# Pacing a side chain under a stream of matmuls: another budget for the steps of a head

**Profiler page.** The page is one execution under the profiler, slowest core; times in us unless marked ns, Lnnn a source line. Parts: engine busy times, 40 slices in busy tenths (PEclk is TensorE's granted clock), DMA queues, the critical chain, the costliest instruction groups (busy, mean ns, idle before and its releaser), DMA issues.

```text
span 2874.4 us, 36550 instructions
## 1 busy us (share of the span) xinstructions
PE 2818.4 (98%) x13018; PEld 2331.4 (81%) x13018; DVE 1846.4 (64%) x3017; ACT 1390.2 (48%) x2408; POOL 1233.3 (43%) x950
## 2 busy tenths in 40 slices
PE   8699999999999999999999999999999999999999
PEld 5488888788888888888788888888888888888888
DVE  8699778867777766556865666655776563333443
ACT  4544555465336633454534553344643473333445
POOL 5256434643463445433554345542455333333333
PEclk9899999999999999999999999999999999999999
DMA  4133332322112311111311131111221122111231
GB/s 150 60 116 99 90 94 78 111 92 93 57 48 68 115 48 50 48 50 48 94 45 48 56 92 45 48 45 52 74 70 57 47 87 63 50 45 44 72 92 57
DMA packets 85573, 201.22 MB, mean 70 GB/s; under 512 B 10312, under 2 KB 27152, under 8 KB 85392
## 3 DMA queue, kind: packets, MB, share of 16 engines
q1 hardware_dynamic: 82256, 190.38, 21.5%
q0 software_dynamic: 2560, 8.39, 1.0%
q10 hardware_dynamic: 576, 0.11, 0.0%
HBM read 190.75 MB, written 8.09 MB: 69 GB/s over the span
## 4 chain that ended last, share of the span: by engine, by line
PE 88%; DVE 7%; issue 2%; ACT 2%; DMA 1%; SPq 0%; DVEq 0%; ACTq 0%
PE bank L557 19%; PE bank L559 19%; PE bank L558 19%; PE ps_out L557 9%; PE ps_out L559 9%; PE ps_out L558 9%; DVE trace L1075 2%; DVE w_lo L1145 2%; DVE trace L1067 1%; PE bank L550 1%; PE bank L631 1%; DVE hid L1169 0%; DMA stat<-mod_rows 0%; ACT L867 0%; PE bank L679 0%
## 5 line engine op out<-in xcount | busy, mean ns | idle before, releaser
L1308 POOL TENSOR_TENSOR hid_lo<-hid,hid_hi 128x512 fp32r<-128x512 f32 x640 | 865.6, 1353 | 1581.2 <-ACT hid_hi L954 1580.9
L557 PE MATMUL bank<-res_lo,w_hi 128*128 128x512 f32 x2432 | 963.3, 396 | 6.2 <-DVE res_lo L1160 3.3
L559 PE MATMUL bank<-res_hi,w_hi 128*128 128x512 f32 x2432 | 953.1, 392 | 0.0
L558 PE MATMUL bank<-res_hi,w_lo 128*128 128x512 f32 x2432 | 951.9, 391 | 0.0
L1169 DVE TENSOR_TENSOR hid<-hid,bank 128x512 f32<-128x512 f32 x576 | 393.3, 683 | 540.8 <-PE bank L559 512.8
L926 ACT ACTIVATE hid<-bank 128x512 f32<-128x512 f32 x576 | 344.0, 597 | 663.9 <-PE bank L559 662.8
L1145 DVE TENSOR_TENSOR w_lo<-w_raw,w_hi 128x768 fp32r<-128x768 f32 (+2 forms) x520 | 513.5, 989 | 177.9 <-ACT w_hi L895 139.6
L895 ACT ACTIVATE w_hi<-w_raw 128x768 fp32r<-128x768 f32 x392 | 331.4, 845 | 540.0 <-PE ps_out L559 513.4
L559 PEld LDWEIGHTS bank<-res_hi,w_hi 128*128 128x128 f32 x2432 | 458.3, 188 | 103.3
L557 PEld LDWEIGHTS bank<-res_lo,w_hi 128*128 128x128 f32 x2432 | 458.8, 189 | 100.5 <-issue 6.7
L558 PEld LDWEIGHTS bank<-res_hi,w_lo 128*128 128x128 f32 x2432 | 459.3, 189 | 86.4
(11 more groups left out here) (179 smaller groups left out, 1624.4 us busy)
## 6 DMA issues: line engine op xcount, KB each, us to landing
w_raw<-in_chunks SPq DMA_DIRECT2D x392, 384.0 KB
w_raw<-in_head_chunks SPq DMA_DIRECT2D x64, 224.0 KB
x_in<-in_xT SPq DMA_DIRECT2D x16, 256.0 KB, 3.6
pre_x<-in_xT SPq DMA_DIRECT2D x14, 256.0 KB, 7.0
soma_rows<-pre_soma SPq DMA_DIRECT2D x14, 256.0 KB, 2.0
soma<-soma_rows SPq DMA_DIRECT2D x14, 256.0 KB, 3.1
out_yT<-acc SPq DMA_DIRECT2D x7, 512.0 KB, 2.8
acc<-in_sidew SPq DMA_DIRECT2D x2, 512.0 KB, 7.1
```

The lines of the kernel that those rows point to most:

```text
L557: mm(out, wh, xl, start=start and i == 0, stop=False, skip_group_check=not lone)
L558: mm(out, wl, xh, start=False, stop=False, skip_group_check=not lone)
L559: last = mm(out, wh, xh, start=False, stop=end, skip_group_check=not lone)
L1308: nc.gpsimd.tensor_tensor(hid_lo[i % DEPTH][:], hid[i % 3][:], f(hid_hi[i % DEPTH][:]), ALU.subtract).then_inc(s_hlo, 1)
```

**Old kernel.**

- measured time: 2875.97 us, median of 3 (2873.36 to 2878.23)
- the profiled execution, its span: 2876.17 us, 2874.4 us
- TensorE matmuls: 2818.4 us busy, 98%
- VectorE: 1846.4 us busy, 64%
- ScalarE: 1390.2 us busy, 48%
- GpSimd: 1233.3 us busy, 43%
- mean granted TensorE clock: 0.993

**Reference program.**

```python
def reference(x, ...):
    x = x + L0(x)   # gates; 16 decaying sums over time; a projection; a layer norm
    x = x + L1(x)   # scores, masked softmax, pooling over the tokens of a sequence
    x = x + L2(x)   # eight experts and a shared one, all of them for every token
    x = x + L3(x)   # a head: gelu layer of width 1024, 192 shared and 64 routed columns
    return x

# L0, its inner part, for d in 0..15 (sequence b):
#   trace_d[t] = alpha_d * trace_d[t-1] + gated[t] * mod_d[t]
#   temporal   = sum_d blend_d * trace_d
# L2, for e in the eight experts and the shared one:
#   out += weight_e[b] * ((silu(h @ Wg_e) * (h @ Wu_e)) @ Wd_e)      (width 1024)
# L3:
#   h = gelu(x @ W1 + b1); out = concat(h @ W2 + b2, h @ We[idx[b]] + be[idx[b]])
```

**Change tried.** The budget of every step of a head becomes 1.1. It was 2.4, since each head step is the first use of its chunk of weights. A trace piece costs 2.1 of credit. No instruction is added or removed; their order on the engines is another.

```diff
 def step_budget(i):
 
+    if STEPS[i][0] == HEAD:
+
+        return 1.1
     return 2.4 if FIRST_USE[STEPS[i][3]] == i else 3.4
```

**Estimate beforehand.** The prediction took TensorE to bound the kernel, with only its idle time and lower clock to win. From 2876 us it took 9 us off at the first two heads and added 2 us for new stops: 2869 us, range 2858 to 2881.

**Effect.** The edit hardly moved the run time (-0.45%).

| | before | after |
|---|---|---|
| measured time, median | 2875.97 us | 2862.79 us (2861.4 to 2864.81) |
| ratio, 95% interval | | 0.9955 (0.9941 to 0.997) |
| span of the profiled execution | 2874.4 us | 2859.6 us |
| TensorE matmuls, busy | 2818.4 us | 2812.2 us |

The change made the kernel 13.2 us faster, 0.45%. In the spans the difference is 14.8 us: TensorE's idle time fell by 8.6 us (from 56.0 to 47.4 us), and the same 13018 matmuls took 6.2 us less, since fewer of them ran at the lower clock (the mean granted clock is 0.993 before and 0.995 after).

What follows compares the result with a forecast made beforehand.

Steps and rivals of the forecast that it cites:

- The step that failed: Head steps with a trace behind nearly every one: VectorE needs 3.3 us, TensorE's matmuls 2.7 us, so TensorE stops.
- Most of the first head's 8 us goes: Window near 500 us: 5.4 us idle plus 3 us of lower clock, most to go; with second head about 9 us.
- A part of the second head's 5 us: Second head's window: 3.2 us idle plus 2 us of lower clock, a part to go; with first head about 9 us.
- The later heads change little: Heads after the first two: the pace is lower there, so little changes; no size given.
- New stops give back 2 us: Expert steps after a head: raised pace brings one or two new stops of a microsecond or two, costing 2 us.
- The rival: Expert steps between first two heads: four or five new stops of 2 to 3 us, 2884 us; slower by over 0.2%: 0.18.

Runs made afterwards that it cites:

- both engines lightened together: Kernel before, order untouched: traces in head steps multiplied and scanned for one half of the channels, their GpSimd additions cut to 128x64; 2867.64 us, ratio 0.9965.

**Why the time fell, and where the prediction was right and wrong.**

The prediction was 2869 us (2858 to 2881), 7 us faster; the kernel became 13.2 us faster, 2862.79 us, inside the range. Direction and range held. One step of the mechanism failed, and two terms of the sum were too small in opposite directions, the gains at the later heads by more; that the total still fell inside the range is in part luck.

**The main cause.** With a trace behind six of the eight steps of the first head, GpSimd had an addition and a low part of the hidden values in nearly each, 2.6 us where TensorE needs 2.7 us, and two gathers besides. It ran without a gap, and VectorE's `w_lo` (the low part of a chunk of weights, a `tensor_tensor` that reads two SBUF tensors, 0.93 us otherwise) took 9.71 us, until 0.8 us after GpSimd's last instruction of the row. The next scan came late, TensorE stopped for 3.66 us, and then worked at the lower clock for a while (the granted clock is 0.97 from 500 to 600 us, 1.00 after the change), its 512-column matmuls taking 0.63 us where they took 0.39 us. The Trainium skill states it in "SBUF — State Buffer", section "Who interferes with whom": a VectorE instruction with both inputs in SBUF contends with a GpSimd instruction that reads SBUF, and whichever issues second is blocked altogether. The trace agrees that the `w_lo` is blocked, and shows it blocked for longer than one GpSimd instruction, over seven in a row; scans and products, whose other input is in PSUM, kept their 677 and 474 ns. The test: cutting only the 13 additions that fell into head steps to an eighth of their size, with the old order and VectorE's work as it was, gave 9.5 us (2867.0 against 2876.5 us); the first head with its eight following steps went from 65.8 to 58.9 us, with the change to 57.0, so this stretch gave 8.8 of the 14.8 us by which the span shrank. The reverse: additions put on GpSimd in the changed kernel, on a tile of their own, in every second step of six heads (24, more than the change had taken away), made it 2875.61 us, no faster than before, with a `w_lo` of 9.21 us and a stop of 3.7 us.

**The step that failed: "VectorE needs 3.3 us where 2.7 us are there, so it falls behind and TensorE stops."** VectorE's sum was a little high (from one low part to the next with a trace between them the trace shows 504.38 to 507.42, 3.0 us), and it was not what made the largest stop. With its trace work in head steps halved, 1.15 us less for each, a `w_lo` still took 10.63 us, and TensorE still stopped for 2.8 us there. The prediction priced a low part at its mean, 1 us, and left GpSimd out; the mean hid one of nearly ten. VectorE's load is the second mechanism, though, at another place: TensorE may not start the head's sum before VectorE has evicted the last expert's. With the trace work halved that stop in the first head fell from 1.83 to 0.86 us. Extra VectorE work in the head steps of the changed kernel, 2 us in every second one, made six such stops of 16.1 us in sum and 2880.3 us of time, with no `w_lo` above 3.6 us.

**Most of the first head's 8 us goes: right.** The stretch gave 8.8 us. With the raised pace but the old credit in head steps it stayed at 65.3 us: this part needs the lighter head steps.

**A part of the second head's 5 us: about right in size, not shown to be by the reason given.** The 32 steps that end with it gave 3.4 us, part of it work that moved to later steps, and the 96 steps behind it 1.6 us, mostly the lower clock that had followed a stop of 2.12 us in its last step. But the raised pace alone, with the old credit in head steps, made the same 128 steps 4.4 us shorter, so what fell where is enough for most of it.

**The later heads change little: wrong, and the largest missing term.** The third head with the steps behind it gave 3.3 us (two stops of 1.07 and 0.94 us), the fourth 3.8 us (stops of 1.96 and 0.81 us). The third is again the head's load: a `w_lo` took 8.44 us there before, and short additions alone took 3.0 us off the stretch. The fourth is not GpSimd's hold: its stops came behind the exponentials of a softmax piece that had fallen between two head steps, with two table loads of 1.28 us on ScalarE. In the traces of all four kernels with the old order these stand there, with stops of 0.81 and 1.94 to 1.96 us; the raised pace alone, with the old credit in head steps, put them three steps ahead of the head and took 4.0 us off it, as the change did. That they are the cause is read from where they stand; they were not moved alone. The kernel with the raised pace alone was 6.3 us faster than before in all, so a good part of the gain outside the first head comes from where pieces happened to fall, and it need not carry over.

**New stops give back 2 us: too low.** In the 56 steps behind the first head's stretch two eviction stops, 1.49 and 0.94 us, came up and the stretch grew by 3.5 us: 2.4 us of it is idle time, none is the clock (granted 1.00), and the rest may be work that moved there. The sixth head got 1.2 us longer, by stops of 0.92 and 1.94 us behind exponentials that now fell into it. The rival, a higher pace that costs more than the heads give, was real in kind; at 4.7 us (3.5 + 1.2) it was a third of the 14.8 us by which the span shrank.

**What stays open.** With both engines lightened together the first head's stretch was 57.9 us, but the whole time, 2867.64 us, was no better than with short additions alone, and a difference of a microsecond lies within its scatter. The profiled execution of that kernel reached the first expert step 4 us later than before; why is open. How the 6.3 us of the raised pace alone would come out under another order was not tried.

**What to carry to other kernels.**

When an elementwise instruction on VectorE is far above its usual duration, look at what GpSimd does meanwhile: in these traces what mattered was whether GpSimd had a gap, and where its instructions added up to nearly the step's length (2.6 of 2.7 us), a `w_lo` was held for as long as the row lasted. Give a background chain its budget per step by the tightest of all engines in that kind of step, and read the longest instance of a group beside its mean. When a schedule changes globally, lay the two traces side by side step by step, since stops that vanish elsewhere can be much of the gain (here an order that differed by its pace alone was 6.3 us faster, where the change gave 13.2). Look too at where a piece that makes ScalarE load tables falls: in a head step of 2.7 us the two loads of 1.28 us went with stops of TensorE, in an expert step, with 18 full matmuls, they did not.

**What was unexpected of the hardware.**

- A VectorE `tensor_tensor` of 0.93 us with two SBUF inputs was held not for one GpSimd instruction but across seven in a row that followed each other without a gap: 9.71 us in the kernel before, 10.63, 9.21 and 9.68 us in three others. In the kernel before it ended at 517.13 us, 0.8 us after GpSimd paused at 516.32.
- A very short pause is enough. With the trace work on VectorE halved, a hold of 6.94 us ended behind a gap of about 0.05 us between two GpSimd instructions, and the later of the two took 1.93 us in place of 1.29.
- Shortening those additions to a quarter of their time (0.31 to 0.34 in place of 1.28 us) was enough: two low parts then took 2.64 us together.
- A stop of TensorE of 3.66 us was followed by 512-column matmuls of 0.63 us, in place of 0.39, at a granted clock of 0.50. Not every stop did that: in the kernel before, the granted clock behind a stop of 1.88 us was 0.55 (878 to 881.5 us); in the kernel after, behind another stop of 1.88 us, it was 1.00 (866 to 870 us). Over the whole kernel the same 13018 matmuls became 6.2 us shorter.
